# Attention steps that carry the next batch's q/k/v products and the routing of the batch behind; the head norm's last product on Pool

## The edit

The q/k/v work of batch b+1 and the routing of batch b-1 both lie inside the 16 attention steps of batch b. The carried products use banks 4 and 5 (`bkA`, `bkB`) in turns. q16, k16, v and the attention result have two buffers each, some of them where the first experts' weights later go, and t1, t2 and qk32 have places of their own:

```diff
+        low = lambda at, n: arena[:, at * EW:at * EW + n]
+        split16 = lambda a: a.bitcast(F16).rearrange("p g (h n) -> p h g n", h=2)
+        wqkv = low(0, EC * 3 * E).rearrange("p (a b) -> p a b", a=EC)
+        attT = [low(3, NG * N).rearrange("p (a b) -> p a b", a=NG), over([NG, N])]
+        q16 = [split16(a) for a in attT]
+        k16 = [split16(low(4, NG * N).rearrange("p (a b) -> p a b", a=NG)), split16(over([NG, N]))]
         wout = over([EC, E])
         xnT = over([EC, N])
-        q16, k16 = (over([NG, N]).bitcast(F16).rearrange("p g (h n) -> p h g n", h=2) for _ in range(2))
         s_sq = over([HG, N])
+        t12 = over([4, N])
+        t1, t2 = (t12[:, 2 * i:2 * i + 2, :].rearrange("p j n -> p (j n)") for i in range(2))
+        qk32 = over([4, N])[:, 0:2, :]
+        vtok1 = over([MB, E])
         xres = over([MB, E])
         C = {k: sb("c_" + k, [P, v.shape[1]]) for k, v in cst.items()}
         ident = C["ident"][:]
...
+        vtok = [sa("vtok", [P, MB, E])[:], vtok1]
         qkn = sa("qkn", [P, 2 * E])
         s_p4 = sa("s_p4", [P, 2, HG, N])
 
-        t1, t2 = s_sq[:, 0:2, :].rearrange("p j n -> p (j n)"), s_sq[:, 2:4, :].rearrange("p j n -> p (j n)")
-        xn2 = s_p4[:, 0]
...
-        xn16 = vtok[:].rearrange("p m e -> p (m e)").bitcast(F16).rearrange("p (m h e) -> p m h e", m=MB, h=2)
-        attT = xnT
+        xn16 = [v.rearrange("p m e -> p (m e)").bitcast(F16).rearrange("p (m h e) -> p m h e", m=MB, h=2) for v in vtok]
```

```diff
-            def sequence(b, before):
-
-                if before is not None:
-                    pe.wait_ge(x1_ready, b * MB)
-                pe.wait_ge(wqkv_in, 16)
-                pe.wait_ge(consts_in, 16 * NCST)
-                pe.wait_ge(memset_done, 1)
-                for m in range(MB):
-                    qkv(b, m)
-                    if m:
-                        qk_transposes(b, m - 1)
-                    if before is not None and m == 2:
-                        pe.wait_ge(xT_sb, b * MB + MB)
-                        for k in range(2):
-                            transposed_rows(before, xn2, xn2_ready, k, x2T_ps, x2T_sb)
-                if before is not None:
-                    logits(before, 0)
-                    for m in range(2, MB):
-                        transposed_rows(before, xn2, xn2_ready, m, x2T_ps, x2T_sb)
-                        logits(before, m - 1)
...
+            def scores(b, i):
+                g, kb = divmod(i, MB)
+                u = b * (NG * MB * HG)
+                for n in range(3):
+                    for j in range(HG):
+                        if n == 0 and i:
+                            pe.wait_ge(sq_done, u + (HG * (i - 1) + j + 1))
+                        elif n == 0 and b:
+                            pe.wait_ge(x1_ready, upto(b - 1, j))
+                        r, kh, qh = slice(D * j, D * j + D), n // 2, n % 2
+                        mm = pe.matmul(bank[j][:, 0:N - P * kb], k16[b % 2][r, kh, g, P * kb:P * kb + P],
+                                       q16[b % 2][r, qh, g, P * kb:N], start=(n == 0), stop=(n == 2))
+                        if n == 2:
+                            mm.then_inc(scores_ps, 1)
+
...
+            def fill(b, i):
+
+                nb, m = b + 1, i // MB
+                pb, lb = b - 1, b + 2
+                if i % MB == 0:
+                    if i == 0 and b >= 2:
+                        table(b - 2, bkB)
+                    if m:
+                        if m > 1:
+                            pe.wait_ge(v_sb, upto(nb, m - 1))
+                        elif b:
+                            pe.wait_ge(x2T_sb, upto(pb, 2))
+                        if m == 2 and b:
+                            pe.wait_ge(logits_sb, b)
+                        if m == 3 and lb < B:
+                            pe.wait_ge(xT_sb, upto(lb, 2))
+                        qk_transposes(nb, m - 1, bkA, bkB)
+                elif i % MB == 1:
+                    if m:
+                        pe.wait_ge(qkT_sb, 2 * upto(nb, m - 1) - 1)
+                    qkv(nb, m, 0, bkA, q_ps)
+                elif i % MB == 2:
+                    if i == 2 and b >= 2:
+                        pe.wait_ge(table_added, b - 1)
+                    elif i == 6 and b:
+                        pe.wait_ge(x2T_sb, upto(pb, 3))
+                    elif i == 10 and lb < B:
+                        pe.wait_ge(xT_sb, upto(lb, 0))
+                    elif i == 14 and b:
+                        pe.wait_ge(places_here, b)
+                    if m:
+                        pe.wait_ge(qkT_sb, 2 * upto(nb, m - 1))
+                    qkv(nb, m, 1, bkB, k_ps)
+                elif m:
+                    if m == 1:
+                        pe.wait_ge(v_sb, upto(nb, 0))
+                    elif m == 2 and lb < B:
+                        pe.wait_ge(xT_sb, upto(lb, 1))
+                    else:
+                        pe.wait_ge(q_roped, upto(nb, m))
+                    qkv(nb, m, 2, bkA, v_ps)
+
...
+            def fill_behind(b, i):
+
+                nb, pb, lb = b + 1, b - 1, b + 2
+                if i == 2 and b:
+                    pe.wait_ge(q_roped, upto(nb, 0))
+                    second_T(pb, 0, bkA)
+                elif i == 3 and b:
+                    pe.wait_ge(k_roped, upto(nb, 0))
+                    second_T(pb, 1, bkB)
+                    pe.wait_ge(x2T_sb, upto(pb, 0))
+                    second_T(pb, 2, bkA)
+                elif i == 5 and b:
+                    pe.wait_ge(qkT_sb, 2 * upto(nb, 0))
...
+            def sequence(b):
+                nb, lb = b + 1, b + 2
+                pe.wait_ge(qk_lo, 2 * MB * (b + 1))
+                pe.wait_ge(v_sb, MB * (b + 1))
+                for i in range(NG * MB):
+                    scores(b, i)
+                    if nb < B and i % MB:
+                        fill(b, i)
+                    if i:
+                        values(b, i - 1)
+                    if nb < B and i % MB == 0:
+                        fill(b, i)
+                    if nb < B:
+                        fill_behind(b, i)
+                    else:
+                        last_fill(b, i)
+                values(b, NG * MB - 1)
+                if nb < B:
+                    pe.wait_ge(v_sb, upto(nb, 3))
+                    if lb < B:
+                        pe.wait_ge(xT_sb, upto(lb, 3))
+                    qk_transposes(nb, 3, bkA, bkB)
+                else:
+                    pe.wait_ge(logits_sb, b)
+                    table(b - 1, bkA)
+                projection(b)
 
...
+                if m >= 2:
+                    pe.wait_ge(xT_sb, upto(0, m - 2))
...
+                second_T(B - 1, m, bank[4 + m % 2])
+                if m:
+                    logits(B - 1, m - 1, bank[3])
```

ScalarE:

```diff
+            def copy_v(b, m, bk):
+                act.wait_ge(v_ps, upto(b, m))
+                if m == 0 and b >= 2:
+                    act.wait_ge(xn2_out, 16 * (b - 1))
+                act.activation(vtok[b % 2][:, m, :], bk[:], ACT.Copy).then_inc(v_sb, 1)
+
+            def head_squares(b, m):
+                act.wait_ge(centred, upto(b, m))
+                act.activation(t2, t1, ACT.Square).then_inc(squares, 1)
+
...
+            def ahead(b, i):
+
+                nb, pb, lb = b + 1, b - 1, b + 2
+                if i == 3 and b:
+                    copy_rows(pb, 0, bkA)
+                elif i == 4 and b:
+                    copy_rows(pb, 1, bkB)
+                    copy_rows(pb, 2, bkA)
+                elif i == 6 and b:
+                    copy_rows(pb, 3, bkB)
+                elif i == 7:
+                    copy_v(nb, 0, bkA)
+                elif i == 8:
+                    copy_v(nb, 1, bkA)
+                    if b:
+                        copy_logits(pb, bkB)
+                        gate_scores(pb)
+                elif i == 10 and lb < B:
+                    copy_first(lb, 0, bkB)
+                elif i == 11 and lb < B:
+                    copy_first(lb, 1, bkA)
+                elif i == 12:
+                    copy_v(nb, 2, bkA)
+                    if lb < B:
+                        copy_first(lb, 2, bkB)
+                elif i % MB == 1 and i > 1:
+                    qkT(nb, i // MB - 1, bkA, bkB)
+                if i % MB == 0 and i:
+                    head_squares(nb, i // MB - 1)
+
...
+            def sequence(b):
+                nb, lb = b + 1, b + 2
+                for i in range(NG * MB):
+                    if nb < B:
+                        ahead(b, i)
+                    else:
+                        last_ahead(b, i)
+                    if i == 1 and b:
+                        row_deviation(b - 1)
+                    square(b, i, 0)
+                    square(b, i, 1)
+                    if nb < B and i % MB == 0 and i:
+                        head_deviation(nb, i // MB - 1)
+                    square(b, i, 2)
+                    fourth(b, i, 1)
+                    square(b, i, 3)
```

(250 more changed lines are left out.)

467 lines of the change are left out of this document (212 added, 255 removed).

## The program it belongs to

```python
x = x + attn(layernorm(x))
x = x + moe(layernorm(x))

def attn(x):                        # per batch
    q, k, v = split(x @ w_qkv, 3)   # 16 heads of 32
    q, k = layernorm(rope(q)) * s + b, layernorm(rope(k)) * s + b
    a = tril((q @ k.T) ** 4)
    return (a / a.sum(-1)) @ v @ w_out

def moe(x):
    scores = sigmoid(x @ gate_weight.T)
    # biased scores: best 2 of 4 groups by their top-2 sums, best 4 experts in them
    # weights: the chosen scores, normalised, times 2.5
    return sum_of_4(w_e * (silu(x @ g_e.T) * (x @ u_e.T)) @ d_e.T) + shared(x)
```

## The kernel as it stood

| what | value |
|---|---|
| time, median of 3 runs | 1266.75 us (1262.48 to 1269.29) |
| span of the profiled execution | 1278.8 us |
| mean granted clock of TensorE | 0.883 |
| TensorE busy, share of the span | 1013.0 us, 79% |
| VectorE busy | 782.5 us, 61% |
| ScalarE busy | 571.1 us, 45% |
| GpSimd busy | 503.3 us, 39% |

### Its profile

How to read it: one execution, slowest core, us unless ns; L and a number is a source line. 1 busy time by engine, 2 the same in 40 slices (tenths; PEclk the granted TensorE clock), 3 DMA queues, 4 the chain that set the end, 5 groups by cost and what they waited for, 6 DMA issues and landing times. The chain is left out here.

```text
span 1278.8 us, 21813 instructions
## 1 busy us (share of the span) xinstructions
PE 1013.0 (79%) x5786; PEld 483.4 (38%) x5787; DVE 782.5 (61%) x1641; ACT 571.1 (45%) x1018; POOL 503.3 (39%) x738
## 2 busy tenths in 40 slices
PE   5956799666997669976588889888888888878893
PEld 2422245222444214442145445344344344434341
DVE  2855578587695885858955866444544545544442
ACT  2377624767147672366735324333333333323330
POOL 0047500556003751026631102555555555555552
PEclk9977898677996689967787889999999999989997
DMA  8015430144501438104445786777877778877774
GB/s 323 1 50 188 159 131 1 50 149 146 183 3 49 140 107 327 69 0 148 148 149 178 264 321 216 188 171 178 187 185 179 170 177 191 192 154 183 169 178 77
DMA packets 76782, 194.36 MB, mean 152 GB/s; under 512 B 9920, under 2 KB 11072, under 8 KB 75328
## 3 DMA queue, kind: packets, MB, share of 16 engines
q1 hardware_dynamic: 58816, 150.58, 34.5%
q0 software_dynamic: 17920, 43.26, 18.9%
HBM read 132.72 MB, written 61.10 MB: 152 GB/s over the span
## 5 line engine op out<-in xcount | busy, mean ns | idle before, releaser
L606 PE MATMUL bank<-arena,xgT 128*128 (+1 forms) x1152 | 287.4, 387 | 4.0 <-ACT xgT L817 3.1
L853 POOL TENSOR_TENSOR s_p<-s_p,c_causal 128x128 f32<-128x128 f32 x256 | 128.8, 530 | 400.0 <-DVE s_p L1193 397.6
L552 PE MATMUL bank<-s_p,vtok 128*32 128x128 f32 (+3 forms) x512 | 118.0, 605 | 95.9 <-DVE arena L1143 49.5
L810 ACT ACTIVATE hT<-bank 128x512 f16<-128x512 f16 x96 | 57.3, 597 | 276.5 <-PE bank L616 264.6
L462 PE MATMUL bank<-arena 128*128 128x512 f32 x384 | 168.6, 597 | 2.0 <-issue 2.0
L606 PEld LDWEIGHTS bank<-arena,xgT 128*128 128x128 f16 x1152 | 109.6, 100 | 133.5 <-issue 44.4
L627 PE MATMUL bank<-wd,hT 128*128 128x512 f16 x576 | 152.7, 405 | 0.7 <-ACT hT L810 0.7
L898 POOL DMA_INDIRECT out<-yy,sidx x80 | 128.4, 1605 | 45.7 <-issue 44.7
L861 POOL TENSOR_TENSOR arena<-arena 128x768 f16<-128x768 f32 x68 | 115.7, 1702 | 71.9 <-ACT arena L684 71.5
L817 ACT ACTIVATE xgT<-bank 128x1024 f16<-128x1024 f16 x96 | 98.2, 1023 | 90.7 <-PE bank L597 89.1
L1367 DVE TENSOR_SCALAR yy<-bank,hsc 128x512 f32<-128x512 f32 x80 | 60.0, 750 | 125.8 <-DMA out<-yy,sidx 106.6
(11 more groups left out here) (155 smaller groups left out, 1453.3 us busy)
## 6 DMA issues: line engine op xcount, KB each, us to landing
wd<-w_scratch SPq DMA_DIRECT2D x82, 512.0 KB
arena<-w_experts SPq DMA_DIRECT2D x34, 768.0 KB, 5.9
w_scratch<-arena SPq DMA_DIRECT2D x34, 768.0 KB, 4.5
arena<-w_scratch SPq DMA_DIRECT2D x17, 1024.0 KB, 8.0
xin<-x SPq DMA_DIRECT2D x5, 1024.0 KB, 9.1
arena<-x SPq DMA_DIRECT2D x4, 1024.0 KB, 7.1
x_scratch<-arena SPq DMA_DIRECT2D x4, 1024.0 KB, 4.5
xn_scratch<-vtok SPq DMA_DIRECT2D x4, 1024.0 KB, 5.0
```

The costliest lines, as they stand in the source:

```text
L552: mm = pe.matmul(bank[6 + n][r, P * kb:N], w, s_p4[:, (i - 1) % 2, j, 0:N - P * kb], start=(kb == 0), stop=(kb == MB - 1), skip_group_chec ...
L606: mm = pe.matmul(bank[2 + k][:], xgT[:, k, xh * EC + c, :], w, start=(c == 0 and xh + wh == 0), stop=(c == EC - 1 and xh == 1))
L853: pool.tensor_tensor(d, d, C["causal"][:], ALU.mult).then_inc(p4_masked, 1)
```

## Expected

TensorE was taken to bound the changed part, but only in turns. Two steady cycles save 46 us, batch 0 costs 45, batch 3 saves 66, the front costs 6: 61 us left, so 1206 us, between 1180 and 1238.

## Measured

Run time went down by 3.0%.

| | before | after |
|---|---|---|
| time, median | 1268.02 us (4 runs) | 1230.82 us (4 runs) |
| ratio | | 0.9703, 95% interval 0.9672 to 0.9735 |
| profiled execution: span (own time) | 1278.8 us | 1230.8 us (1232.57 us) |
| mean granted clock | 0.883 | 0.893 |
| TensorE / VectorE / ScalarE / GpSimd busy, us | 1013 / 783 / 571 / 503 | 970 / 736 / 566 / 544 |

The account below looks back on a forecast made before the run.

Parts of the forecast that it names:

- Which engine bounds, and that the stretches fold together: Steady cycles: TensorE bounds in turns, 132 us of work; the q/k/v stretch goes into the attention stretch's gaps; VectorE about 112 us.
- The gaps in a steady cycle: Batches 1 and 2: in-order engines with two shared banks leave some 20 us of gaps; 145 us a cycle, saving 23 each.
- The attention clock: Attention stretch: steadier work lifts the granted clock from 0.72 to perhaps 0.85, taking up to 9 us off.
- Batch 0: First batch: took 90 us, now carries batch 1's products, so about 135 us, a cost of 45 us.
- the front: Ahead of batch 0: lengthened by the product on Pool over four blocks in a chain, 6 us taken off the gain.
- The last batch: Batch 3 carries no products: 168 us become 107 of attention and projection less some 5 of reciprocals, saving 66 us.
- The product on Pool: Head norm's product on GpSimd: some 2.2 us for 1,024 columns, lengthening the front; 6 us over four chained blocks.

## Afterwards

### Why the prediction was right in direction and too large in size

**The main cause.** The q/k/v products, which had 58 us of each cycle to themselves, now run inside the attention steps, where TensorE had been busy 59 of 92 us. That overlap is worth 39 us: the kernel before with the new finish alone (a small reciprocal between two transposes in place of a full one) took 1260.15 us, and with the overlap added to it, and the head norm's product kept on VectorE, 1221.55 us. By the traces of the two the last projection of the attention part ends at 652.9 and at 615.4 us, 37.5 us apart. The overlap comes with the routing's new places and second buffers, and no run takes these apart from it. The new finish adds 6 us by the medians (1266.61 to 1260.15 us) and 12 by the traces (665.3 to 652.9 us); the product on GpSimd takes 9 us back (1221.55 against 1230.82 us; 11 by the traces, 615.4 against 626.0 us).

**Which engine bounds, and that the stretches fold together: right.** TensorE is still the busiest engine of a cycle: its busy time fell from 130-133 us to 119, below the 123 to 132 us that were forecast for it. VectorE took 114 and 112 us, where about 112 were forecast.

**The gaps in a steady cycle: the term that was mis-sized.** The prediction put 20 us of gaps on TensorE's work and came to 145 us a cycle, from 168; the cycles took 153.0 and 153.5 us, with 33 to 35 us in which TensorE was idle, and had taken 167.6 and 165.1 us before. 19 to 20 us of that idle time are four waits for the normalised q and k: the norm is a chain of six operations over three engines and takes 8 us, and only one attention step lies between its start and the transposes. With that wait taken away (the transposes read a constant table) the kernel took 1211.71 us, 19 us less. The saving of two cycles was 26 us (14.7 and 11.6) where 46 were forecast.

**The attention clock: half right.** The prediction let it rise from 0.72 to perhaps 0.85. The lines view of batch 1 before (332 to 499 us) and of batch 2 after (359 to 512.6 us) has the products with v (first row) and those that make q, k and v (second row):

```profile
L552 PE MATMUL bank<-s_p,vtok 128*32 128x512 f32 (+3 forms) x128 | 30.8, 615 | 24.6 <-DVE arena L1143 12.2 <-POOL s_p L853 12.1
L462 PE MATMUL bank<-arena 128*128 128x512 f32 x96 | 41.8, 593 | 0.2 <-issue 0.2
```

```profile
L547 PE MATMUL bank<-s_p,vtok 128*32 128x512 f32 (+3 forms) x128 | 16.6, 462 | 9.9 <-POOL s_p L1073 7.5 <-DVE arena L1375 2.2
L484 PE MATMUL bank<-arena 128*128 128x512 f32 x96 | 48.0, 646 | 3.7 <-DVE rb L1307 3.1 <-ACT arena L876 0.4 <-ACT arena L836 0.2
```

The products with v did get faster (mean 615 to 462 ns), but the products of q, k and v got slower (593 to 646 ns, and 679 in the other steady cycle), as they now stand behind waits: the mean clock of a cycle stayed at 0.83 to 0.84. Around one wait (385 to 391 us) the granted clock was 0.50, the lower of the two levels, 1.2 GHz. With four unread products ahead of each such wait the mean clock of a cycle was 0.91 to 0.92 and the kernel took 1215.03 us, some 12 us less once the kernel before in the same session is taken into account. The Trainium skill, "TensorE: Matmul & The Clock Gate", section "HAM oscillation — how this bites in real kernels", describes the same: waits between bursts of products throttle the array again and again, each time at a cost behind the wait. This trace agrees: 8.17 us of work behind a wait take 5.41 us when the wait is filled.

**Batch 0: a little too careful.** It grew by 36.8 us (89.9 to 126.7, first scores to end of projection), where 45 were taken off; the front, the part ahead of the first scores, grew by 3.2 us, not by 6. These 11 us hide part of what the other two terms had too much, 20 us in the cycles and 13 in the last batch.

**The last batch: a term left out, and one too large.** It was taken as the old attention and projection, 107 us, less 5 us of reciprocals, and took 113.4. The 5 us were not there: with the old finish put back into the changed kernel the last batch took 114.2 us, 0.8 more. That is 4 of the 11 us that it lacked. And the old q/k/v stretch had also held batch 2's second transposes and logits, which now lie in the last batch's steps. The lines view of after, 512.6 to 626 us, has the largest of them:

```profile
L499 PE MATMUL bank<-gwT,arena 128*128 128x16 f32 x32 | 7.0, 375 | 0.0
L518 PE MATMUL bank<-ra,rb 128*128 128x128 f16 x64 | 5.5, 264 | 2.0 <-DVE rb L1341 2.0
L472 PE MATMUL bank<-c_ident,arena 128*128 128x128 f32 x16 | 2.2, 280 | 0.0
```

The logits take 7.0 us in one piece, at 542.6 to 549.6 us, and ScalarE and VectorE wait 6.8 and 10.4 us for what lies behind them. The tables (L518) of two batches stand here instead of one. The place of finish behind the routing piece is not the cause as far as a run can tell: with finish ahead of it the last batch took 110.6 us, but it took 109.3 in the run with eight unread products ahead of the earlier batches' waits, which left the last batch as it was. These passengers take 12 us of TensorE by the rows (7.0 for the logits, 2.2 for the transposes, half of the 5.5 for the second table), room enough for the other 7 us; that they cost the batch this time is read from the trace and was not tried.

**The product on Pool: counted in the front alone.** The prediction priced it at 2.2 us (it took 2.07) and left it out of the cycles, as work off a loaded engine. It is a link of the very chain that TensorE waits for: on VectorE it took 1.25 us and the kernel 9.3 us less. That VectorE was loaded did not matter: with the product back it was busy 115 and 114 us of a 150 us cycle. The Trainium skill, "GPSIMD Engine Reference", section 3.1, gives an addition of two tensors on GpSimd 1.96 times VectorE's time at 2,048 columns; here, for a product at 1,024 and with a broadcast operand, it was 1.65 times (2.07 against 1.25 us).

The sum by the traces, for the front, batch 0, the two cycles and the last batch: forecast -6 - 45 + 46 + 66 = 61 us, found -3 - 37 + 26 + 53 = 39 us. The forecast counted from a cycle of 168 us, where the four batches' ends lie 165.1 to 167.6 us apart; that is 5 us of the 22.

### What to carry to other kernels

When two stretches are folded together, add up what each engine must do, but then follow the longest dependent chain of the carried work through all engines: what it takes, against what lies between its start and its first reader, is the gap that stays. Moving an operation to an idle but slower engine pays only if it is not in that chain. And a stretch that is dissolved leaves its small passengers somewhere: list them all before the batch that carries nothing is called short.

### What the runs showed of the hardware

- One wait of TensorE cost twice: 4.02 us idle, and 2.8 us more in the work behind it at the lower clock. Four unread float32 products ahead of each such wait raised the clock of a cycle from 0.84 to 0.91, and the attention part ended 7.3 us sooner with them.
- The reciprocal of 128x512 float32 takes 3.35 us on VectorE, five times a product of that size (0.69 us). A transpose of that size in 32x32 blocks takes 0.70 us and a reciprocal of 128x16 0.26 us, so two transposes with a small reciprocal between them do the same in 1.7 us where, as here, each block holds one value per column.
- A VectorE square of 128x512 took 1.86 us, not 0.69, when it started 0.33 us into a 1.64 us subtraction on GpSimd; it ended 0.55 us after it. The trace of the kernel after has the same pair five times (at 103.1, 232.0, 298.9, 384.2 and 451.8 us), each at 1.86 to 1.87 us, and two squares that started 0.05 us into the product of the norm on GpSimd (at 270.7 and 423.6 us) took 2.41 us; all seven ended 0.55 us after the GpSimd operation. No run isolated it. The Trainium skill, "SBUF — State Buffer", section "🔬 SBUF: two separate sides", states that a VectorE operation with two SBUF inputs and a GpSimd operation share a port pair as a lock, held for a whole instruction; these rows agree.
